# Context keys and values of layers 1 to 3: batch 0's keys ahead of the attention, the rest between the first unit's maximum steps

## The diff under test

In layers 1 to 3 only the keys of batch 0 are made before the first run of the layer. The values of batch 0, and keys and values of batches 1 to 3, become 28 jobs that TensorE gives out in the context run: eight ahead of the first maximum piece, then two with every two pieces of the first 23. They go through the three `exp_ring` banks and `pv_bank`. ScalarE takes every value job to `v_all`, and writes each key job twice from PSUM (f16 to `k1c`, f32 to a scratch in the memory of the exponentials); GpSimd subtracts the two to make `k2c`. SyncE loads the context of batches 2 and 3 and stores the keys of batches 1 to 3 behind the first unit's loads. In layer 1 the value bias of the context attention is no longer added to the values; GpSimd adds it, times its gate, to the local result.

```diff
+JOBS = [("v", 0, c) for c in range(4)] + [(kind, b, c) for b in range(1, B) for kind in "kv" for c in range(4)]
+JOBS_FIRST, JOBS_NEXT, SCRATCH = 8, 2, 8
@@ SyncE
+            def k_rest(r):
+                g = r.ctx
+                sp.wait_ge(k_out[0], 48 * (B // 2 * g + 1))
+                loads_start(r)
+                c_load(r, g, 2)
+                k_store(r, g, 1)
+                c_load(r, g, 3)
+                k_store(r, g, 2)
+                k_store(r, g, 3)
...
                         if not r.local:
+                            if r.layer:
+                                k_rest(r)
                             for i in range(2):
                                 sp.wait_ge(k_out[i], 48 * (B // 2) * (r.ctx + 1))
-                            if r.layer == 1:
-                                loads_start(r)
                         loads(r)
@@ GpSimd
+            def key_seconds(r):
...
+                    pool.wait_ge(k_1, 4 * n + c + 1)
+                    pool.wait_ge(k_f, len(KEY_JOBS) * (g - 1) + m + 1)
+                    pool.tensor_tensor(k2c[:, b % 2, lo:hi], scratch[m % SCRATCH][:, 0:hi - lo], k1c[:, b % 2, lo:hi],
+                                       ALU.subtract).then_inc(k_2, 1)
...
+                    pool.wait_ge(o_n, NT * 2)
+                    pool.tensor_scalar(vb_now, row(BV[2], D), lgate[:, 2:3], None, ALU.mult).then_inc(vb_row, 1)
+                    pool.wait_ge(vb_row, 1)
+                    pool.tensor_tensor(on_loc[:, :, :], on_loc[:, :, :], vb_now.unsqueeze(1).broadcast_to([P, NT, D]),
+                                       ALU.add).then_inc(vb_add, 1)
@@ ScalarE
+            def kv_split(r):
...
+                    act.activation(k1c[:, b % 2, lo:hi], bank[:, 0:hi - lo], ACT.Identity, bias=col(BK[r.index])
+                                   ).then_inc(k_1, 1)
+                    act.activation(scratch[m % SCRATCH][:, 0:hi - lo], bank[:, 0:hi - lo], ACT.Identity,
+                                   bias=col(BK[r.index])).then_inc(k_f, 1)
@@ TensorE
-                for k, _ in r.pieces(first=True):
-                    piece(0, 0, k, first=True)
-                for k in range(r.ahead):
-                    piece(1, 1, k)
+                given = 0
+                starts = [(0, k, True) for k, _ in r.pieces(first=True)] + [(1, k, False) for k in range(r.ahead)]
+                for at, (n, k, first) in enumerate(starts):
+                    if r.ctx and at % JOBS_NEXT == 0:
+                        upto = min(len(JOBS), JOBS_FIRST + at)
+                        for i in range(given, upto):
+                            kv_job(r, i)
+                        given = upto
+                    piece(n, n, k, first=first)
+                if r.ctx:
+                    for i in range(given, len(JOBS)):
+                        kv_job(r, i)
+                    for i in range(len(JOBS) - 4, len(JOBS)):
+                        kv_free(r, i)
                 unit(0, 0, prev=False)
```

More of the change, by code:

```diff
@@ L154, with kv_jobs @@
 LOCAL = 1
+def kv_jobs():
+    return [("v", 0, c) for c in range(4)] + [(kind, b, c) for b in range(1, B) for kind in "kv" for c in range(4)]
+JOBS = kv_jobs()
+KEY_JOBS = [(b, c) for kind, b, c in JOBS if kind == "k"]
+JOBS_FIRST, JOBS_NEXT = 8, 2
+SCRATCH = 8
 IN_DMAS = 16 * 2 // 2
@@ L300, in flamingo @@
                   for m in (wfcT[:, :], wprT[:, :, :].rearrange("p c d -> p (c d)"))]
+        scratch = [m[:, i, :, :].rearrange("p b q -> p (b q)")[:, 512 * h:512 * h + S2 // 4 + 1]
+                   for m in early_mem for i in range(2) for h in range(2)]
         ctx_raw = o_all[:, :, :].rearrange("p u q -> p (u q)")[:, 0:2 * KT * D].rearrange(
@@ L317, in flamingo @@
         xs = [q1c, q2c]
+        vb_now = a12[:, 0, :]
         onT = qf
@@ L352, in flamingo @@
         q_ps, q_f, q_1, q_2, q_out, q_out2 = [sem(n) for n in ("q_ps", "q_f", "q_1", "q_2", "q_out", "q_out2")]
-        k_ps, v_ps, k_1, k_2, v_ok = [sem(n) for n in ("k_ps", "v_ps", "k_1", "k_2", "v_ok")]
+        k_ps, v_ps, k_1, k_f, k_2, v_ok, vb_row, vb_add = [
+            sem(n) for n in ("k_ps", "v_ps", "k_1", "k_f", "k_2", "v_ok", "vb_row", "vb_add")]
         lk_ps, lk_1, lk_2, lk_out, lv_ok = [sem(n) for n in ("lk_ps", "lk_1", "lk_2", "lk_out", "lv_ok")]
@@ L452, in k_prep @@
                                      maskT[2 * R * (1 - i):2 * R * (1 - i) + 2 * R, :, :]).then_inc(mask_x, 16)
-                for b in range(B):
[L454 to L460, removed]
+                if r.layer:
+                    k_store(r, g, 0)
+                    sp.wait_ge(q_out, 16 * (12 + 8 * r.layer))
+                    sp.wait_ge(q_out2, 16 * 4 * r.layer)
+                    if r.layer == 1:
+                        sp.wait_ge(padded, 16 * B * 2)
+                        sp.wait_ge(lk_out, 16 * 12)
+                        loads_start(RUNS[LOCAL])
+                    return
@@ L461, in k_prep @@
+                for b in range(B):
+                    sp.wait_ge(ctx_e, 4 * b + 4)
+                    sp.dma_start(ctxT_d[b], ctxT[:, b % 2, :]).then_inc(ctx_out[b % 2], 16)
+                    if b == 0:
+                        ctx_load(3)
                     k_store(r, g, b)
                     if b == 1:
[L464 to L472, removed]
@@ L473, in k_prep @@
-                        if r.layer == 1:
[L474 to L478, removed]
+                        sp.wait_ge(q_out, 16 * 12)
+                        sp.wait_ge(padded0, 16 * B)
+                        sp.wait_ge(dconst, 9)
+                        sp.wait_ge(prep_w, 10)
@@ new lines, in k_prep @@
+                        sp.wait_ge(prep_v, 10)
+                        sp.wait_ge(prep_m, QT)
+                        sp.wait_ge(k_out[0], 48)
+                        loads_start(r)
+            def k_rest(r):
+                g = r.ctx
+                sp.wait_ge(k_out[0], 48 * (B // 2 * g + 1))
+                loads_start(r)
+                c_load(r, g, 2)
[3 more added lines that the diff above has]
+                k_store(r, g, 3)
@@ L644, in expert_bias @@
                                            WSCALE, None, ALU.mult).then_inc(e_w1, 1)
+            def key_seconds(r):
+                g, w = r.ctx, S2 // 4
+                for m, (b, c) in enumerate(KEY_JOBS):
+                    n = B * g + b
+                    lo = c * w + min(c, 1)
+                    hi = lo + w + (c == 0)
+                    if c == 0:
+                        pool.wait_ge(k_out[b % 2], 48 * (n // 2))
+                    pool.wait_ge(k_1, 4 * n + c + 1)
+                    pool.wait_ge(k_f, len(KEY_JOBS) * (g - 1) + m + 1)
+                    pool.tensor_tensor(k2c[:, b % 2, lo:hi], scratch[m % SCRATCH][:, 0:hi - lo], k1c[:, b % 2, lo:hi],
+                                       ALU.subtract).then_inc(k_2, 1)
             def unit_v(r):
+                if r.ctx:
+                    key_seconds(r)
                 v = v_loc if r.local else v_all
@@ L697, in _ @@
                 if l == 1:
+                    pool.wait_ge(o_n, NT * 2)
[3 more added lines that the diff above has]
+                                       ALU.add).then_inc(vb_add, 1)
+                    pool.wait_ge(vb_add, 1)
                     pool.wait_ge(o_n, NT * 3)
@@ L779, in normT @@
                     act.activation(xnT[:, m * 512:m * 512 + 512], PB[m], ACT.Copy).then_inc(ln_xt, 1)
+            def kv_split(r):
+                g, w, m = r.ctx, S2 // 4, 0
+                act.wait_ge(pv, FREE_PT + r.step0)
+                for kind, b, c in JOBS:
+                    n, bank = B * g + b, PB[4 + JOBS.index((kind, b, c)) % 4]
+                    if kind == "v":
+                        k = 4 if c < 3 else 1
+                        pr = P if c < 3 else TAIL
+                        act.wait_ge(v_ps, 4 * n + c + 1)
+                        act.activation(v_all[0:pr, b, 4 * c:4 * c + k, :],
+                                       bank[0:pr, 0:k * VW].rearrange("p (k d) -> p k d", k=k), ACT.Copy
+                                       ).then_inc(v_ok, 1)
+                        continue
+                    lo = c * w + min(c, 1)
+                    hi = lo + w + (c == 0)
+                    if c == 0:
+                        act.wait_ge(k_out[b % 2], 48 * (n // 2))
+                    if m >= SCRATCH:
+                        act.wait_ge(k_2, 4 * (B * g + 1) + m - SCRATCH + 1)
+                    act.wait_ge(k_ps, 4 * n + c + 1)
+                    act.activation(k1c[:, b % 2, lo:hi], bank[:, 0:hi - lo], ACT.Identity, bias=col(BK[r.index])
+                                   ).then_inc(k_1, 1)
+                    act.activation(scratch[m % SCRATCH][:, 0:hi - lo], bank[:, 0:hi - lo], ACT.Identity,
+                                   bias=col(BK[r.index])).then_inc(k_f, 1)
+                    m += 1
+                act.wait_ge(k_2, 4 * B * (g + 1))
             def k_split(r):
@@ L783, in k_split @@
                 w = S2 // 4
```

(44 more changed lines are left out.)

## What the kernel has to compute

```python
def xattn(q_in, ctx, Wq, Wk, Wv, Wo, ...):           # layers 0 to 3
    Q = heads(q_in @ Wq + bq); K = heads(ctx @ Wk + bk); V = heads(ctx @ Wv + bv)
    A = softmax(Q K^T / sqrt(8) (+ mask in layer 3))
    return merge(A V) @ Wo + bo
# layer 1 alone: keys and values twice, of x itself (local) and of ctx (global)
out = sigmoid(gate) * out_l + (1 - sigmoid(gate)) * out_g
# each layer
x = x + tanh(g_xattn[l]) * xattn(layernorm(x), ...)
x = x + tanh(g_ffn[l]) * ffn(layernorm(x))
```

## The kernel as it stood

| engine | busy us | share of the span |
|---|---|---|
| TensorE | 1568.4 | 88% |
| VectorE | 1344.5 | 75% |
| ScalarE | 1174.2 | 66% |
| GpSimd | 142.1 | 8% |

### Its profile

How to read it: one execution, slowest core, us unless ns; L and a number is a source line. 1 busy time by engine, 2 the same in 40 slices (tenths; PEclk the granted TensorE clock), 3 DMA queues, 4 the chain that set the end, 5 groups by cost and what they waited for, 6 DMA issues and landing times.

```text
span 1783.6 us, 45505 instructions
## 1 busy us (share of the span) xinstructions
PE 1568.4 (88%) x15403; PEld 652.6 (37%) x15403; DVE 1344.5 (75%) x2285; ACT 1174.2 (66%) x2201; POOL 142.1 (8%) x231
## 2 busy tenths in 40 slices
PE   5789999978778999996997799999778999999867
PEld 3422222246232222224675122222453333333345
DVE  4689999745769999974784899999347777777358
ACT  3368888842545888883894488888443666666636
POOL 4000000012000000002121000000100000000012
PEclk9889999989897999997899699999887999999979
DMA  8922222205542222220115322222172211111001
GB/s 275 292 77 76 91 76 75 83 1 150 182 134 61 91 76 75 90 60 12 48 61 154 118 76 76 91 75 62 38 230 62 62 60 60 60 61 60 29 13 36
DMA packets 91729, 156.46 MB, mean 88 GB/s; under 512 B 15623, under 2 KB 41758, under 8 KB 91646
## 3 DMA queue, kind: packets, MB, share of 16 engines
q1 hardware_dynamic: 86846, 145.54, 26.4%
q0 software_dynamic: 1792, 4.66, 0.8%
q10 hardware_dynamic: 3008, 5.13, 0.8%
HBM read 119.13 MB, written 35.14 MB: 86 GB/s over the span
## 4 chain that ended last, share of the span: by engine, by line
PE 55%; DVE 18%; issue 11%; DMA 6%; SPq 5%; ACT 2%; POOL 1%; DVEq 0%; ACTq 0%; POOLq 0%
PE pv_bank L1512 17%; DVE mx L1063 12%; PE exp_ring L1478 10%; PE score_ring L1464 9%; DMA qp<-ms 4%; PE exp_ring L1493 4%; PE score_ring L1664 3%; PE exp_ring L1675 3%; PE exp_ring L1496 2%; DMA k_d<-k2c 2%; SPq L529 2%; PE score_ring L1403 1%; PE score_ring L1577 1%; PE exp_ring L1410 1%; ACT early L835 1%
## 5 line engine op out<-in xcount | busy, mean ns | idle before, releaser
L835 ACT ACTIVATE early<-exp_ring 128x512 f32<-128x512 f32 (+1 forms) x1728 | 930.6, 597 | 328.4 <-PE exp_ring L1478 172.7
L1063 DVE TENSOR_REDUCE mx<-score_ring 128x2 f32<-128x802 f32 (+2 forms) x832 | 764.5, 966 | 71.2 <-PE score_ring L1464 56.3
L1464 PE MATMUL score_ring<-kp,qp 64*128 64x401 f16 (+4 forms) x2688 | 503.1, 350 | 71.8 <-DVE mx L1063 47.6
L1512 PE MATMUL pv_bank<-early,vg 128*32 128x256 f32 (+1 forms) x6912 | 557.6, 393 | 2.9 <-issue 2.0
L1478 PE MATMUL exp_ring<-qp,kp 64*128 64x512 f16 (+2 forms) x1312 | 366.2, 390 | 17.9 <-DMA qp<-ms 16.2
L1464 PEld LDWEIGHTS score_ring<-kp,qp 64*128 64x128 f16 (+2 forms) x2688 | 155.8, 100 | 270.3 <-DVE mx L1063 160.0
L1512 PEld LDWEIGHTS pv_bank<-early,vg 128*32 128x32 f32 (+1 forms) x6912 | 140.5, 108 | 209.9 <-issue 122.4
L1478 PEld LDWEIGHTS exp_ring<-qp,kp 64*128 64x128 f16 (+2 forms) x1312 | 92.0, 95 | 308.0 <-ACT early L835 241.9
L661 POOL COPY vg<-v_all 128x416 f32 (+1 forms) x48 | 25.4, 533 | 884.4 <-PE pv_bank L1512 833.4
L1493 PE MATMUL exp_ring<-qp,kp 64*64 64x512 f16 x832 | 86.4, 403 | 6.9 <-issue 3.7
L1056 DVE CUSTOM_DVE_ANT_0 wfcT<-score_ring,mask_add 128x802 f16<-128x802 f32 x64 | 63.6, 994 | 32.2 <-PE score_ring L1464 25.6
(11 more groups left out here) (241 smaller groups left out, 1243.9 us busy)
## 6 DMA issues: line engine op xcount, KB each, us to landing
kp<-k_d SPq DMA_DIRECT2D x128, 400.2 KB, 3.2
qp<-q_d SPq DMA_DIRECT2D x160, 256.0 KB, 3.3
k_d<-k1c SPq DMA_DIRECT2D x32, 400.2 KB, 8.2
ctxT<-ctxT_d SPq DMA_DIRECT2D x12, 800.5 KB, 6.0
k_d<-k2c SPq DMA_DIRECT2D x16, 400.2 KB, 9.2
q_d<-qp ACTq DMA_DIRECT2D x1, 4096.0 KB, 23.0
ctxT_d<-ctxT SPq DMA_DIRECT2D x4, 800.5 KB, 9.3
o_all<-in_ctx SPq DMA_DIRECT2D x4, 768.0 KB
```

The source lines that it names most:

```text
L835: act.activation(pt[g][0:rows_, 2 * h:2 * h + 2, :], bank[0:rows_, :].rearrange("p (i q) -> p i q", q=S), ACT.Exp).then_inc(exped, 1)
L1063: dve.tensor_reduce(dst, src, AX.X, ALU.max).then_inc(score_free, 1)
L1464: ins = pe.matmul(pa[slot][q, z, 0:w], qp1[par][rows_, i, qt * P + q.start:qt * P + q.stop], kp1[par][rows_, at:at + w], start=True, stop= ...
L1512: ins = pe.matmul(po[R * j:R * j + R, 0:S], vg[par][0:rows_, s, j, :], pt[g][0:rows_, j, :], start=(s == 0), stop=(s == r.kt - 1))
```

## Forecast, written ahead of the run

The landing of batch 3's key store, awaited before the first unit's maxima, was to be the new bound at layers 1 to 3. Gains of 3 + 1 + 4 = 8 us gave 1777 us, range 1763 to 1790.

## Timing with the edit

About level: a run takes 0.18% less time than it did.

The changed kernel takes 1782.59 us (median of 16 runs), the kernel before 1785.05 us beside it; the ratio is 0.9982 with a 95% interval of 0.9974 to 0.999. That is a gain of 2.5 us where 8 were forecast; the time itself lies in the range of 1763 to 1790.

The account below looks back on a forecast made before the run.

Parts of the forecast that it names:

- The local run of layer 1: Start of layer 1: without three batches of keys ahead, the first piece comes at 434 instead of 450.01, about 16 us earlier.
- The store as the new bound: Context runs: SyncE waits for batch 3's key store before sending the first unit's maxima; 6 us taken for its landing.
- Layer 1 was to keep 3 us: Layer 1's context run: maxima go out 12 to 13 us later against about 16 us gained, leaving about 3 us.
- The eight jobs ahead of the first piece: Layer 1's context run: eight jobs on TensorE before the first maximum piece, put at some 6 us.
- Batch 3's keys were to be given out: Context runs: given out with pieces 14 and 16, about 13 to 15 us after the first, at 0.905 us a piece.
- Layer 1's sum: Layer 1: eight jobs, pieces up to batch 3's keys, ScalarE's and GpSimd's parts, then landing; maxima 12 to 13 us later.
- Layer 2 was to gain 1 us: Layer 2: first piece about 972 instead of 981.33, store landed near 997, maxima out about 998.5 instead of 999.60.
- layer 2's figures: Layer 2: batch 3's key store lands near 997 and the maxima go out at about 998.5.
- Layer 3 was to gain 4 us: Layer 3: like layer 2, but longer maxima hide more of the store; a gain of about 4 us.
- The other side of the forecast: Each last key store takes 4 us longer behind queued context loads and stores; all three layers lose that, time 1789 us.

## Looking back

### Why the prediction was half right: the path was found, its length was not

**The main cause.** The change starts the attention sooner, and hands most of that back to one chain in each context run: batch 3's keys are now made between the maximum steps, and SyncE sends the first unit's maxima only when the store of those keys has landed. After the starts of layers 1 to 3 the first maximum piece comes 7.97, 10.44 and 9.21 us sooner; from it to the first fill of `exp_ring` (TensorE's first scores for the first unit's exponentials, which need the maxima) it takes 8.02, 10.54 and 5.53 us longer. With the same jobs (the 28 parts of the key and value work) in an order that gives these keys out four jobs sooner the kernel took 1772.41 us, with them four jobs later 1795.35, against 1782.59 for the change as it is and 1785.05 before. With SyncE's wait moved behind the first unit and the maxima issued ahead of other loads it took 1769.14. By the ratios to the kernel before, 0.87% against 0.18 and, measured again, 0.23%, the change gains some four to five times as much without that wait and with the maxima first.

**The local run of layer 1: right.** It was to start at 434 without three batches of keys ahead of it, and started at 434.26 (before: 450.01).

**The store as the new bound: right, and its landing too long.** 6 us were allowed from the issue of the last key store; it took 4.4 to 4.5 in the three layers of the changed kernel.

**Layer 1 was to keep 3 us and kept none: here the sum failed.** The maxima were to go out 12 to 13 us later, measured against the shift of the local run; it was 14.7 (546.96 against 548.01 less the 15.75 us of the shift). Four links were too short or had no number:

- The eight jobs ahead of the first piece were to cost 6 us and cost 7.4 (513.91 to 521.35). Their first 24 matmuls took 4.16 us at a granted clock of 0.68. In a second profiled execution of the same kernel these ran at 1.00 and took 2.94 us, and the eight jobs 5.79. So 6 us was right at full clock, 2.4 GHz. The stretch of the changed kernel (us, then busy time of TensorE, its weight loads, VectorE, ScalarE and GpSimd, granted clock, DMA share, GB/s):

```profile
513.91:518.07 4.16, 4.16 (x25) 4.16 (x26) 0.00 (x0) 1.19 (x2) 0.00 (x0) 0.68 0.00 0
```

- Batch 3's keys were to be given out 13 and 15 us after the first piece; it was 13.8 and 15.8, as a piece with jobs beside it takes 1.08 us (17.27/16) instead of 0.905.
- What ScalarE and GpSimd do with them had no number. From the last two of these jobs to the store it took 4.2 us (537.13 to 541.34). Four GpSimd subtractions of 0.89 to 0.96 us run one behind the other there, 3.89 us from the first to the store (537.45 to 541.34). ScalarE's two copies come at nearly the same pace, 0.97 us a job; its last copy ended at 540.21 and the last subtraction began at 540.36, so a faster GpSimd alone would have gained little.
- Once the store has landed, SyncE first issues two loads for unit 2, and the maxima go out 1.08 us behind the landing (545.88 to 546.96). Layer 1's sum has no term for it; layer 2's figures leave 1.5 us there, 997 to 998.5.

The landing, 1.5 us shorter than allowed, made up for a part. What was left at the issue of the maxima went in their transfer, 2.20 us instead of 1.59, and the layer had begun 0.43 us sooner anyway.

As to the subtraction: the Trainium skill, GPSIMD Engine Reference, section 3.1 (Elementwise), gives about 2.6 cycles per element at 1.2 GHz for an operation of two inputs, by which 400 elements are an estimated 0.87 us. The trace agrees nearly, with a median of 0.948 us; VectorE's operation of the same size, which adds the bias and subtracts from PSUM, took 0.638.

**Layer 2 was to gain 1 us: right at the point that was forecast, and worth nothing.** The maxima were sent at 998.37, as predicted (998.5), though by errors that cancel: the first piece came at 970.63 where 972 stood, the last of batch 3's keys were given out 18.0 us behind it (988.65) instead of the 15 of layer 1's sum, and the store landed in 4.42 us instead of 6. And the prediction stopped at the issue, and took the transfer for as long as before. Behind 0.66 MB of loads issued within the microsecond before it, it took 2.67 us instead of 1.61, and after the layer's start the first fill came when it had come before (46.97 us against 46.87). With the maxima issued ahead of those loads the transfers in the three layers took 1.61, 1.59 and 1.61 us instead of 2.20, 2.67 and 1.96, and the kernel 1775.02 us. The Trainium skill, DMA: Bandwidth & Descriptors, section on queues, rings and completion order, says that each DMA engine consumes descriptors in ring order, with no barrier between their writes. The longer transfer behind the loads agrees with that order, though no run here parts the ring from the DMA engines behind it.

**Layer 3 was to gain 4 us: right at the first fill, 3.68.** Of that, 2.36 us are lost behind it, from the first fill to the end (428.68 to 431.04; 430.97 in the second execution of the changed kernel). 1.95 of them stand behind the last unit's maxima: from there to the end it took 113.18 us instead of 111.23. This stretch goes with the granted clock. Among the kernels with the change it took 113.2 us in the four executions with a mean clock of 0.86 there, 112.1 and 112.4 at 0.88, and 111.9 at 0.89; the kernel before had 111.23 at 0.89. So some 1.3 of the 1.95 us go with the clock. Why it was lower there, and whether the change causes it, is open, with one profiled execution of the kernel before. The step from the second unit to the third, 22.27 us instead of 21.28, was 21.61 in the second execution of the changed kernel.

**The other side of the forecast** was slower stores, 4 us a layer, and 1789 us. It did not come about: the landing was shorter than allowed, and the loss lay ahead of the store and behind it.

**What stays open besides.** The four rebuilt kernels that were faster than the change gain 2 to 4 us more in their medians than the three first fills explain in their single profiled executions (6.3 us with the keys sooner, 2.4 with the later wait, 3.9 with the maxima first, 11.3 with both edits on SyncE). Layer 1 begins at 414.90 to 416.82 in those executions, at 418.30 in the changed kernel and 419.21 in its second execution, though no edit touches what is ahead of it. The mean granted clock up to there was 0.95 in the four, 0.93 and 0.94 in the two, which goes the same way; why it differed wasn't tried.

### What to carry to other kernels

Work that is spread into a gap is only free if its last result is not waited for at the gap's end: follow the last piece through every engine, its store, the landing and whoever waits for the landing, and give out first the piece with the longest tail. Read a gain where the bounding engine starts again (here TensorE's first fill), not where a transfer is issued. A small transfer that others wait for goes ahead of bulk loads, and a wait for all stores goes to the first load that needs them.

### What the runs showed of the hardware that was not expected

In layer 2 TensorE ran at full clock (1.00, 2.4 GHz) through the later part of the stage with jobs, 980 to 995, and lost it again behind it: TensorE waited 5.51 us for the store and the maxima, and in the course of this wait the granted clock fell to half (0.51 in 1000 to 1005, 1.2 GHz). Both kernels thus begin the first unit at half clock, and the busier stage ahead bought nothing at the first fills. The windows of the changed kernel at the start of layer 2 (stretch, us, then busy time of TensorE, its weight loads, VectorE, ScalarE and GpSimd with counts, granted clock, DMA share, GB/s):

```profile
990.00:995.00 5.00, 5.00 (x39) 3.49 (x38) 3.77 (x7) 3.46 (x8) 2.76 (x3) 1.00 0.49 143
995.00:1000.00 5.00, 0.45 (x4) 0.10 (x2) 2.76 (x3) 0.23 (x2) 1.00 (x2) 1.00 0.61 195
1000.00:1005.00 5.00, 2.17 (x10) 0.60 (x10) 1.89 (x2) 2.43 (x4) 0.00 (x0) 0.51 0.55 177
```

The same windows of the kernel before, where TensorE was paced by the maximum pieces all the while:

```profile
990.00:995.00 5.00, 3.06 (x12) 0.58 (x12) 5.00 (x6) 0.00 (x0) 0.00 (x0) 0.50 0.00 0
995.00:1000.00 5.00, 2.62 (x12) 0.64 (x12) 4.50 (x8) 0.00 (x0) 0.00 (x0) 0.50 0.44 133
1000.00:1005.00 5.00, 2.69 (x12) 0.70 (x10) 4.54 (x5) 2.29 (x4) 0.00 (x0) 0.50 0.43 136
```

Where batch 3's keys were given out four jobs sooner, TensorE's wait ahead of the first fill of this layer is 0.90 us instead of 5.51; the clock then fell only behind the first fills, to 0.51 in 995 to 1000, and was back at a mean of 0.80 in 1000 to 1005.
